# Residual stage of a two-part transformer kernel: three buffers, and normalising two tiles behind the eviction

**Trace summary.** One profiled execution on the slowest core, in us unless ns is written; L12 is line 12 of the kernel. 1 busy time (PEld: TensorE's weight loads), 2 busy tenths in 40 slices (PEclk: granted clock), 3 DMA queues, 4 the chain that ended last, 5 costly groups with the idle time before them and its releaser, 6 DMA issues.

```text
span 3679.8 us, 161690 instructions
## 1 busy us (share of the span) xinstructions
PE 3523.8 (96%) x70540; PEld 2672.5 (73%) x70540; DVE 3186.8 (87%) x4422; ACT 2870.8 (78%) x5288; POOL 2575.2 (70%) x2106
## 2 busy tenths in 40 slices
PE   6999999869999999999999999999999999999996
PEld 2222222357888888888888888888888888888885
DVE  7999999578888889888888888898888888888884
ACT  3999999757777777878777877778777877777774
POOL 3222111278888888888888888888888888888884
PEclk8999999989999999999999999999999999999999
DMA  4110000034444444444444444444444444444442
GB/s 122 39 42 23 24 19 19 13 93 110 119 114 119 117 120 117 115 119 113 128 112 117 119 114 126 115 114 118 116 117 122 114 120 115 130 115 116 111 115 73
DMA packets 210250, 366.48 MB, mean 100 GB/s; under 512 B 37106, under 2 KB 81734, under 8 KB 209222
## 3 DMA queue, kind: packets, MB, share of 16 engines
q1 hardware_dynamic: 209482, 355.05, 35.2%
HBM read 236.73 MB, written 111.67 MB: 95 GB/s over the span
## 4 chain that ended last, share of the span: by engine, by line
PE 48%; DVE 14%; ACT 8%; issue 5%; POOL 4%; ACTq 0%; POOLq 0%; DVEq 0%
PE PA L1367 8%; PE PB L1443 8%; PE PD L1395 6%; PE PD L1456 6%; PE PB L1367 4%; PE PC L1417 4%; PE PC L1495 3%; DVE T L1752 3%; PE PA L1426 3%; PE PC L1471 3%; DVE T L1742 2%; DVE T L1746 2%; POOL T L1279 2%; DVE ss L1758 2%; ACT OT L1599 1%
## 5 line engine op out<-in xcount | busy, mean ns | idle before, releaser
L1261 POOL TENSOR_TENSOR T<-T 128x1024 f32<-128x1024 f32 x384 | 907.6, 2380 | 8.4 <-DVE T L1752 8.4
L1279 POOL TENSOR_TENSOR T<-T,rn 128x1024 f32<-128x1024 f32 x384 | 731.4, 1905 | 27.7 <-POOL rn L1272 1.3
L1367 PE MATMUL PA<-Wqkv,XS 128*128 128x512 f32 x2304 | 633.1, 410 | 10.0 <-DVE XS L1706 9.0
L759 DVE TENSOR_REDUCE negmax<-p_max 128x1 f32<-128x1024 f32 x512 | 588.9, 1215 | 15.5 <-PE p_max L659 13.5
L821 ACT ACTIVATE E<-p_low 128x512 f32<-128x512 f32 x1024 | 554.0, 596 | 27.8 <-PE p_low L683 17.1
L1367 PEld LDWEIGHTS PA<-Wqkv,XS 128*128 128x128 f32 x2304 | 417.0, 194 | 80.9 <-DVE XS L1706 10.6
L1724 DVE TENSOR_REDUCE sm<-Ew 128x16 f32<-128x1024 f32 x192 | 233.7, 1217 | 237.5 <-ACT Ew L1585 237.5
L1758 DVE TENSOR_REDUCE ss<-SQ 128x32 f32<-128x2048 f32 x192 | 436.9, 2276 | 0.0
L1395 PE MATMUL PD<-ident,T 128*128 128x128 f32 x3072 | 410.7, 277 | 17.5 <-POOL T L1279 16.2
L1443 PEld LDWEIGHTS PB<-ET,VW 64*64 64x64 f32 x24576 | 376.3, 135 | 44.0 <-DVE T L1752 28.9
L1443 PE MATMUL PB<-ET,VW 64*64 64x32 f32 x24576 | 397.9, 220 | 8.9 <-DVE T L1752 4.7
(11 more groups left out here) (167 smaller groups left out, 7003.5 us busy)
## 6 DMA issues: line engine op xcount, KB each, us to landing
VW<-v_rows SPq DMA_DIRECT2D x768, 256.0 KB, 4.6
v_rows<-Vs SPq DMA_DIRECT2D x192, 512.0 KB, 3.4
Wraw<-in_Wqkv SPq DMA_DIRECT2D x40, 192.0 KB, 4.9
QA<-parts_q SPq DMA_DIRECT2D x384, 16.0 KB
KA<-parts_k SPq DMA_DIRECT2D x192, 32.0 KB
fs<-XC SPq DMA_DIRECT2D x48, 127.0 KB
parts_q<-AO SPq DMA_DIRECT2D x8, 384.0 KB, 2.6
parts_k<-AO SPq DMA_DIRECT2D x8, 384.0 KB, 3.3
```

Of the source, the lines that this page charges most:

```text
L759: dve.tensor_reduce(negmax[:, qh, c, qt:qt + 1], p_max[:, k % 2, :], axis=AX.X, op=ALU.max, negate=True).then_inc(s_mr.sem, 1)
L1261: pool.tensor_tensor(out=t_, in0=t_, in1=T2[:, i * HALF:(i + 1) * HALF], op=ALU.add).then_inc(ad.sem, 1)
L1279: pool.tensor_tensor(out=t_, in0=t_, in1=rn[:, p, i * LH:(i + 1) * LH].unsqueeze(2).broadcast_to([P, LH, LD]), op=ALU.mult).then_inc(no.se ...
L1367: mm = pe.matmul(pair[:, half, :], XS[:, b, i, 1:P + 1], Wqkv[:, l % 2, j, lo:lo + 512], start=(k == 0), stop=(k == 2))
```

**Timings so far.**

| | us |
|---|---|
| median of 3 runs | 3682.41 |
| lowest and highest | 3681.78, 3684.14 |
| the profiled execution's own time | 3681.55 |
| its span in the profile | 3679.8 |
| PE busy | 3523.8 (96%) |
| DVE busy | 3186.8 (87%) |
| ACT busy | 2870.8 (78%) |
| POOL busy | 2575.2 (70%) |

**Computes.**

```python
def reference(X, Wq, bq, ..., Wo, bo, <ffn weights>, c, wmod):      # X is 4 x 1024 x 128
    mod = (silu(c) @ wmod).reshape(4, 6, 1, -1)
    sa, ca, ga, sb, cb, gb = (mod[:, i] for i in range(6))
    ga = (2 * (ga >= 0) - 1) * maximum(abs(ga), 0.25)      # gb likewise
    h = layernorm(x) * (1 + ca) + sa
    x = x + ga * attention(h, Wq, bq, Wk, bk, Wv, bv, Wo, bo)   # 16 heads of 8, over all 1024 rows
    h = layernorm(x) * (1 + cb) + sb
    for i in range(6):                                          # windows of 32, 16 heads of 64
        y = local_attention_layer(shift_tokens(y), ...) + y     # y starts as h
        y = ffn_layer(shift_tokens(y), ...) + y
    return x + gb * y
```

**Modification.** Result, gated and normalised rows and the small statistics get three buffers instead of two, with the waits that guard them moved from t-2 to t-3. The two PSUM tiles keep two buffers. Normalising and both halves of the modulation are issued for tile t-2 instead of t-1 in the programs of ScalarE, VectorE and GpSimd, and two tiles are left for after the loop instead of one.

```diff
@@ -849,16 +849,17 @@
 
 
     m = Memory(nc)
+    DEEP = 3
     X, ident, mod, AO, woT, bv = w["X"], w["ident"], w["mod"], w["AO"], w["woT"], w["bv"]
-    aoT = m.sb("aoT", [P, 2, B, P])
-    gated = m.sb("gated", [P, 2, B, D])
+    aoT = m.sb("aoT", [P, DEEP, B, P])
+    gated = m.sb("gated", [P, DEEP, B, D])
     stats = m.sb("stats2", [P, B, 6])
-    mv = m.sb("mv2", [P, 2, B, 2])
+    mv = m.sb("mv2", [P, DEEP, B, 2])
     power = m.sb("power2", [P, B])
     minus = m.sb("minus2", [P, B])
-    rstd = m.sb("rstd2", [P, 2, B])
-    shift = m.sb("shift2", [P, 2, B])
-    hn = m.sb("hn2", [P, 2, B, D])
+    rstd = m.sb("rstd2", [P, DEEP, B])
+    shift = m.sb("shift2", [P, DEEP, B])
+    hn = m.sb("hn2", [P, DEEP, B, D])
     p_t = m.ps("p_t2", [P, 2, B, P])
     p_w = m.ps("p_w2", [P, 2, B, D])
     s_pw = m.count("s_pw2")
@@ -870,14 +871,14 @@
     s_n = m.count("s_n2")
     s_x = m.count("s_xn")
     s_h = m.count("s_h2")
-    s_xm = [m.count(f"s_xm{p}", 16) for p in range(2)]
+    s_xm = [m.count(f"s_xm{p}", 16) for p in range(DEEP)]
 
     def on_sp(sp):
         for t in range(NT):
             sp.wait_ge(s_d.sem, s_d.at(t, 2))
-            sp.dma_start(w["x_mid"][:, :, t, :], gated[:, t % 2, :, :]).then_inc(s_xm[t % 2].sem, 16)
-        for p in range(2):
-            sp.wait_ge(s_xm[p].sem, s_xm[p].at(NT // 2 - 1))
+            sp.dma_start(w["x_mid"][:, :, t, :], gated[:, t % DEEP, :, :]).then_inc(s_xm[t % DEEP].sem, 16)
+        for p in range(DEEP):
+            sp.wait_ge(s_xm[p].sem, s_xm[p].at((NT - 1 - p) // DEEP))
 
     def on_pool(pool):
         pool.memset(power[:, :], -0.5).then_inc(s_pw.sem, 1)
@@ -890,18 +891,19 @@
                 .then_inc(s_h.sem, 1)
 
         for t in range(NT):
-            p = t % 2
+            p = t % DEEP
             pool.wait_ge(s_d.sem, s_d.at(t))
-            if t >= 2:
-                pool.wait_ge(s_n.sem, s_n.at(t - 2))
+            if t >= DEEP:
+                pool.wait_ge(s_n.sem, s_n.at(t - DEEP))
             pool.tensor_tensor(out=rstd[:, p, :], in0=mv[:, p, :, 1], in1=power[:, :], op=ALU.pow).then_inc(s_r.sem, 1)
             pool.tensor_tensor(out=shift[:, p, :], in0=mv[:, p, :, 0], in1=minus[:, :], op=ALU.mult)\
                 .then_inc(s_r.sem, 1)
             pool.wait_ge(s_r.sem, s_r.at(t, 2))
             pool.tensor_tensor(out=shift[:, p, :], in0=shift[:, p, :], in1=rstd[:, p, :], op=ALU.mult)\
                 .then_inc(s_r.sem, 1)
-            if t > 0:
-                modulate(t - 1)
+            if t > 1:
+                modulate(t - 2)
+        modulate(NT - 2)
         modulate(NT - 1)
         pool.wait_ge(s_h.sem, s_h.at(NT - 1))
 
@@ -922,16 +924,16 @@
             if t >= 2:
                 pe.wait_ge(s_d.sem, s_d.at(t - 2, 1))
             for b in range(B):
-                mm = pe.matmul(p_w[:, t % 2, b, :], aoT[:, t % 2, b, :], woT[:, :], start=True, stop=True)
+                mm = pe.matmul(p_w[:, t % 2, b, :], aoT[:, t % DEEP, b, :], woT[:, :], start=True, stop=True)
             mm.then_inc(s_w.sem, 1)
 
     def on_act(act):
 
         def normalise(t):
-            p = t % 2
+            p = t % DEEP
             act.wait_ge(s_r.sem, s_r.at(t))
-            if t >= 2:
-                act.wait_ge(s_x.sem, s_x.at(t - 2))
+            if t >= DEEP:
+                act.wait_ge(s_x.sem, s_x.at(t - DEEP))
             for b in range(B):
                 n = act.activation(hn[:, p, b, :], gated[:, p, b, :], ACT.Identity, bias=shift[:, p, b:b + 1],
                                    scale=rstd[:, p, b:b + 1])
@@ -939,27 +941,28 @@
 
         for t in range(NT):
             act.wait_ge(s_t.sem, s_t.at(t))
-            if t >= 2:
-                act.wait_ge(s_w.sem, s_w.at(t - 2))
-            act.activation(aoT[:, t % 2, :, :], p_t[:, t % 2, :, :], ACT.Identity, bias=bv[:, :]).then_inc(s_tc.sem, 1)
-            if t > 0:
-                normalise(t - 1)
+            if t >= DEEP:
+                act.wait_ge(s_w.sem, s_w.at(t - DEEP))
+            act.activation(aoT[:, t % DEEP, :, :], p_t[:, t % 2, :, :], ACT.Identity, bias=bv[:, :]).then_inc(s_tc.sem, 1)
+            if t > 1:
+                normalise(t - 2)
+        normalise(NT - 2)
         normalise(NT - 1)
 
     def on_dve(dve):
 
         def modulate(t):
             dve.wait_ge(s_n.sem, s_n.at(t))
-            dve.tensor_tensor(out=X[:, :, t, :], in0=hn[:, t % 2, :, :], in1=mod[:, 4, :, :], op=ALU.mult)\
+            dve.tensor_tensor(out=X[:, :, t, :], in0=hn[:, t % DEEP, :, :], in1=mod[:, 4, :, :], op=ALU.mult)\
                 .then_inc(s_x.sem, 1)
 
         for t in range(NT):
-            p = t % 2
+            p = t % DEEP
             dve.wait_ge(s_w.sem, s_w.at(t))
-            if t >= 2:
-                dve.wait_ge(s_xm[p].sem, s_xm[p].at(t // 2 - 1))
-                dve.wait_ge(s_n.sem, s_n.at(t - 2))
-            dve.tensor_tensor(out=gated[:, p, :, :], in0=p_w[:, p, :, :], in1=mod[:, 2, :, :], op=ALU.mult)\
+            if t >= DEEP:
+                dve.wait_ge(s_xm[p].sem, s_xm[p].at(t // DEEP - 1))
+                dve.wait_ge(s_n.sem, s_n.at(t - DEEP))
+            dve.tensor_tensor(out=gated[:, p, :, :], in0=p_w[:, t % 2, :, :], in1=mod[:, 2, :, :], op=ALU.mult)\
                 .then_inc(s_d.sem, 1)
             dve.wait_ge(s_d.sem, s_d.at(t, 1))
             dve.tensor_tensor(out=gated[:, p, :, :], in0=gated[:, p, :, :], in1=X[:, :, t, :], op=ALU.add)\
@@ -970,15 +973,16 @@
             i.then_inc(s_d.sem, 1)
             dve.wait_ge(s_d.sem, s_d.at(t, 3))
             dve.memset(w["spare"][:, :], 0.0)
-            if t >= 2:
-                dve.wait_ge(s_r.sem, s_r.at(t - 2))
+            if t >= DEEP:
+                dve.wait_ge(s_r.sem, s_r.at(t - DEEP))
             for b in range(B):
                 i = dve.bn_aggr(mv[:, p, b, :], stats[:, b, :])
             i.then_inc(s_d.sem, 1)
             dve.wait_ge(s_d.sem, s_d.at(t, 4))
             dve.tensor_scalar_add(mv[:, p, :, 1:2], mv[:, p, :, 1:2], LN_EPS).then_inc(s_d.sem, 1)
-            if t > 0:
-                modulate(t - 1)
+            if t > 1:
+                modulate(t - 2)
+        modulate(NT - 2)
         modulate(NT - 1)
 
     on_sp(nc.sync)
```

**Predicted.** VectorE was to bound the residual stage at 3.45 us a tile; its end at 749.0 instead of 757.3 us saves 8.3, all reaching the end: 3682.4 - 8.3 = 3674.1 us, between 3671.0 and 3678.0.

**Outcome.** About level: a run takes 0.21% less time than it did.

The changed kernel takes 3675.05 us (median of 17 runs, 3672.29 to 3677.89); the kernel before took 3682.41 (17 runs, 3679.55 to 3684.34). The ratio is 0.9979, with a 95% interval of 0.9973 to 0.9986: 7.4 us less, and the interval allows 5 to 10. The profiled execution took 3676.79 us.

What follows compares the result with a forecast made beforehand.

Steps and rivals of the forecast that it cites:

- VectorE becomes the bound, at 3.45 us a tile.: Residual stage: with normalising two tiles behind, VectorE's own work of 3.45 us a tile should set the pace.
- GpSimd, forecast at 3.4: Residual stage: GpSimd's contended pass per tile, statistics 2.2 us and addition 1.26, just below VectorE's 3.45.
- The third gated buffer isn't what pays: the stores land in 2.6 us.: Residual stage: a third buffer for gated rows was expected not to bring the gain, since stores land in 2.6 us.
- TensorE's work is 3.1 us a tile.: Residual stage: TensorE's work per tile put at 3.1 us, below VectorE's 3.45.
- The tail grows from 5.3 to 5.9 us.: End of the residual stage, after the last statistics: three additions of 1.27 us behind GpSimd's contended work, 5.9 us against 5.3.
- The sum: Residual stage: last gating at 740.25, statistics done at 743.1, end at 749.0 instead of 757.3; 8.3 us less, giving 3674.1.
- the prediction's 2.85: End of the residual stage: last tile starts at 740.25 and its statistics are done at 743.1 us.
- The chances: Whole kernel: faster by over 0.2% 0.64, within 0.2% 0.32, slower by over 0.2% 0.04.
- The whole of it reaches the end: Layers after the residual stage: they begin behind a barrier, so the whole 8.3 us gain shortens the kernel.
- the way to the slower side: Start of the layers: TensorE's clock returning later, at 0.5; two such stretches would cost 12 us, 3686; slower by over 0.2% 0.04.

**Why the prediction was right, and where its sum was off.**

**The cause of the measured 7.4 us.** The order of ScalarE's program. Before, ScalarE normalised tile t-1 before it evicted tile t+1, so that the matmuls of tile t+1, and then VectorE's gating of it (its first instruction on a tile), waited for statistics, GpSimd's small operations and normalising of tile t-1; two tiles took 9.62 us and VectorE waited 2.0 us of it for matmuls. With the lag of two tiles alone and two buffers as before, the kernel took 3677.06 us and the stage (from the start of the first gating to the end of the last addition) 33.39 us instead of 39.99; with three buffers alone it took 3682.58 us and the stage 39.96, as before. The kernel before, run beside these two, took 3683.25. With VectorE's and GpSimd's lag alone the stage took 40.93 us. So of the 7.63 us that the stage lost, the lag brings 6.6 and the buffers, on top of the lag only, 1.03 (by the traces; the times of the whole kernel don't resolve 1 us here).

**Both halves of the lag are needed.** With ScalarE's lag alone the stage took 36.11 us, 3.9 us less than before; VectorE and GpSimd's lag, which alone cost 0.9 us, then brings the other 3.75 (36.11 to 32.36). It keeps VectorE from waiting for rows that are still being normalised (0.47 us once in two tiles with ScalarE's lag alone), and it also places GpSimd's addition of 1.27 us beside VectorE's statistics (732.26 in the trace after) instead of beside its addition. Without it, VectorE's addition took 1.53 us instead of 0.69 once in two tiles. The prediction didn't take the two apart.

**"VectorE becomes the bound, at 3.45 us a tile."** Right: 3.50 us, without a wait in front of any gating from the second tile on. GpSimd, forecast at 3.4, is as close: 13.27 us busy of 14.00, beside VectorE's 13.42. The 0.05 us a tile is found between statistics and product: the scalar addition of the epsilon takes 0.22 us instead of 0.17 where GpSimd's addition is running, and the product starts later by as much.

**"The third gated buffer isn't what pays: the stores land in 2.6 us."** Right that it isn't what pays, and no trace shows a gating waiting for a store; but with the lag in place the third set of buffers is worth something, and the prediction gave it nothing. Without it, the gating of tile t waits for the normalising of tile t-2; the third tile came 0.7 us later and each of the last four 0.06 to 0.07 us more; the stage was 1.03 us longer.

**"TensorE's work is 3.1 us a tile."** An overestimate that cost nothing. It was read where the granted clock was 0.50, that is 1.2 GHz: 2.07 us of output matmuls and 1.06 of transposes. In the trace after, most tiles had a clock of 1.00 (2.4 GHz) and 1.16 and 0.60 us, 1.8 together; the granted clock of the steady stretch rose from 0.68 to 0.84. The gain doesn't come from that clock: the last tile's matmuls took 2.08 us at a clock of 0.50 (738.11) and still ended 0.9 us before their gating (741.07), and in the run with two GpSimd additions left out the steady clock was 0.74, two of its tiles had matmuls of 2.07 us or more, and the tiles came every 3.50 us all the same.

**"The tail grows from 5.3 to 5.9 us."** Here the sum was off: it grew to 6.24. The prediction let GpSimd's three additions run one behind the other, 2.2 us after the last statistics, and gave VectorE's last product (normalised rows times the modulation) no time of its own. Two of its terms missed, in opposite ways, so that 5.9 came closer, by luck, than its terms did: the additions started after 1.87 us already, but the product took 1.27 us instead of 0.69, with two inputs from SBUF while GpSimd's additions of the two tiles before ran, and GpSimd then waited 0.63 us for it. With those two additions left out, the product took 0.69 us again and the stage was 0.58 us shorter, 31.78 instead of 32.36. The Trainium skill ("SBUF — State Buffer", section "Who interferes with whom") says that a VectorE instruction with two SBUF inputs contends with a GpSimd instruction that reads SBUF; the traces agree, with 1.27 and 1.53 us instead of 0.69 where the product or the addition came into a GpSimd addition that was already running, while the gating at 737.56 in the trace after, which reads one input from PSUM, took 0.68 beside a GpSimd instruction that had started at 737.13.

**The sum.** Forecast were 8.3 us of stage and 3674.1 us; measured were 7.63 us of stage and 3675.05 us. The missing 0.7 is the tail's excess (0.34), the later start of the last gating (23.15 us after the first instead of 22.95) and the way from the last gating to the end of its statistics (2.97 us instead of 2.85). This last way took 2.98 us before the change too (749.02 to 752.00), so the prediction's 2.85 was too short for the old trace already and this part of the miss isn't an effect of the change. The chances gave 0.64 to a gain of over 0.2%: the measured one is 0.21%, and its interval, 0.14 to 0.27%, lies on both sides of that line.

**"The whole of it reaches the end", and the way to the slower side.** Six of the seven traces have 2922.5 to 2923.3 us from the last addition to the end of the span; the profiled execution of the changed kernel has 2924.7, which is why its span is only 4.8 us shorter. The kernel with the lag and two buffers has 2922.9, and the changed kernel with two GpSimd additions left out 2922.6, so it isn't the change that lengthens the layers; why that one execution took longer there isn't shown. By the medians of 17 runs the whole kernel gained 7.36 us, within 0.3 of the stage's 7.63. The feared later return of the clock didn't come: 0.74 in the first 20 us of the layers and 1.00 in the next, against 0.76 and 1.00 before.

**What to carry to other kernels.**

In a pipeline of engines, look for the place where an engine's program puts late work of an old tile ahead of early work of a new one: that order makes a ring, and it isn't seen in the semaphores. To lag the late work by one more tile takes it away; more buffers without the new order change nothing, and the new order with the old buffers brought six sevenths of the stage's gain here. When VectorE and GpSimd both get close to full, look at which of their instructions now fall together, at the end of the stage too.

**What the runs showed of the hardware.**

An instruction of VectorE with two SBUF inputs waits nearly all of a GpSimd addition out. In the kernel with ScalarE's lag alone, it was issued at 733.72 and ended at 735.25 us, and GpSimd's addition had ended at 734.69; the rest, 0.56 us, is a little less than the 0.69 us that it takes by itself. The other way round the loss was smaller: GpSimd's power (128x4) took 1.39 us instead of 1.01 where VectorE's product of 0.68 us had started 0.17 us before it, and its small multiplication 0.53 instead of 0.20 to 0.25 beside VectorE's addition.

TensorE's granted clock, from first gating to last addition, was 0.76 after and 0.63 before. That the more even work raised it isn't shown: in the steady stretch it was 0.84 in the trace of the changed kernel and 0.74 in that of the same kernel with two GpSimd additions left out, at the same pace of 3.50 us, and 0.77 in the kernel with VectorE's and GpSimd's lag alone, against 0.68 before, at the same 9.62 us for two tiles. It saved nothing, as TensorE wasn't what the tiles waited for any more.
